# Fp32 states of a reservoir scan in a small buffer, copied on by GpSimd

## The chip, the cores and the metric

The kernel runs on one core of one Trainium2 chip. The metric is the time of one execution in device microseconds; three executions of the kernel before gave 607.97, 608.24 and 609.96 us, median 608.24 us. Everything said of where that time goes is read from one profiled execution.

## What is computed

The input is x, 8 batches of 512 tokens, 64 channels, 2 signals. First comes a token mixer of four attentions of head width 8 per batch, then a layer norm, and then the part that this change touches: a reservoir (an echo state network) that walks over the 512 tokens one after the other, for all 8 batches at once, with 256 states each.

```
h  = tok(x)                                       # 4 attentions a batch -> (8, 512, 128)
x_norm = ln(layernorm(h)); xin = x_norm @ W_in.T  # (512, 8, 256)
def res_step(prev, xt):                           # 512 steps, each needs the one before
    new = tanh(xt + prev @ W_res.T)
    new = 0.95 * new + 0.05 * prev
    return new
h = h + readout(res_states) * gate + readout(ssm_states) * (1 - gate)
h = h + layernorm(h)                              # the FFN stage adds nothing else for this width
```

The state-space branch (ssm_states) is a scan without a matrix and does not depend on the reservoir.

## The kernel before

The kernel is one program with an instruction list for each engine, written out by hand. Its order does not come from a scheduler: every engine's list is the loop below, and semaphores tie the lists together.

The 512 tokens are 32 bodies (`i`) of 16 steps (`t`). The reservoir keeps y = tanh(.) instead of the blended state, and carries what the pre-activation of the step before has left. In one step

- ScalarE waits for `pre_ready` and reads 16 values per partition (2 halves of the 256 states by 8 batches) from PSUM three times: L687 writes tanh in fp16 (`y16`), L688 writes tanh in fp32 into the state tensor `ys` (semaphore `acted`), L690 writes the scaled carry `kp` in fp32 (`kp_ready`).
- VectorE subtracts the fp16 part: L1096 makes `y_lo` from `ys` and `y16`, L1100 makes `kp_lo`, the low part of the carry (`kp_lo_ready`).
- TensorE multiplies: L1533 res_hi by y16 (4 matmuls), res_lo by y16 (4), L1540 the carry's high part, in most steps a filler L1544 of 112 columns, then L1533 res_hi by y_lo (4), and L1548 the carry's low part, which releases `pre_ready` of the next step. Behind it stand pads (L1583) and work of the attention.

Bodies 0 to 23 (`FIRST_DECAY` is 24) run beside the attention. In every body one attention tile of the 32 is worked on: after step `t` of the scan `tiles_at` calls `work` with p = t, t + 16 and t + 32 for three tiles. On VectorE p = 1 to 4 is a maximum over 512 scores (L978, from PSUM), and p = 10, 12, 14 and 16 are the low parts of the probabilities (L1010, both inputs in SBUF); p = 16 is step 0 of the next body. GpSimd in these bodies has only two short instructions a body, L503 and L510, for the norm.

`ys` holds the states as 16 rows (half and batch) of 128 tokens, so the 16 values of one token lie 512 bytes apart (256 in the last quarter, where a row is 64 tokens). Later a running sum over tokens (`one_row` L1198, `two_rows`, `two_halves`, with `carry_in` at a border) turns y into the blended state in place, and the readout multiplies it.

Of the kernel before, what the change touches and what calls it, by code (L numbers as in the profile page):

```python
# [28 lines left out]
B, L, C = 8, 512, 64  # L29
D = C // 8  # L30
P = 128
# [4 lines left out]
NH = H // P  # L36
STEPS = 16
BODIES = L // STEPS
# [22 lines left out]
def build(nc, x, w_wall, w_mats, w_rows, out):  # L61
    ctx = ExitStack()
    with ctx:
        def sb(name, shape, dt=F32):
            return ctx.enter_context(nc.sbuf_tensor(name, shape, dt))

        def sem(name):
            return ctx.enter_context(nc.semaphore(name))
# [91 lines left out]
        h_last, gate_last = last[:, 0, :, :], last[:, 1, :, :]  # L160


        y16 = sb("y16", [P, NH * B], F16)
        y_lo = sb("y_lo", [P, NH * B], F16)
        kp = sb("kp", [P, NH * B])
# [96 lines left out]
        xd_ready = sem("xd_ready")  # L262
        y16_ready = sem("y16_ready")
        acted = sem("acted")
        kp_ready = sem("kp_ready")
        lo_ready = sem("lo_ready")
        kp_lo_ready = sem("kp_lo_ready")
# [45 lines left out]
        def tile_q(j):  # L313
            return j // B

        def tiles_at(work, p, newest):
            for lag in range(3):
                j = newest - lag
                if 0 <= j < NT:
                    work(p + STEPS * lag, j)  # L320
# [28 lines left out]
        FIRST_DECAY = NT - AHEAD + 1  # L349
# [5 lines left out]
        HALF = P // 2  # L355
# [16 lines left out]
        def span_of(n):  # L372
            return P if n < L - P else P // 2

        def states(n):
            first = n - n % span_of(n)
            return ys[:, first * PER_ROW:(first + span_of(n)) * PER_ROW].rearrange("p (r t) -> p r t", t=span_of(n))

        def state(n):
            return states(n)[:, :, n % span_of(n)]  # L380

        def sums(m, j):
            if j < FULL:
                return states(tile_q(j) * P)[:, m * B + j % B, :]
            first = L - P + (j - FULL) // (B // 2) * HALF
            row = m * B + (j - FULL) % (B // 2) * 2
            return states(first)[:, row:row + 2, :].rearrange("p r t -> p (r t)")
# [66 lines left out]
        def _(pool):  # L454
            g = nc.gpsimd
# [44 lines left out]
            def norm_root(j):  # L500
                pool.wait_ge(stat_ready, j + 1)
                small_j = small[:, j % 2, :]
                g.tensor_tensor(small_j[:, 2:4], small_j[:, 0:2], minus_half[:, :].to_broadcast([P, 2]), ALU.pow).then_inc(norm_ready, 1)  # L503

            def gate_scale(j):
                pool.wait_ge(norm_ready, j + 1)
                if j > 1:
                    pool.wait_ge(gate_raw, j - 1)
                small_j = small[:, j % 2, :]
                g.tensor_scalar(small_j[:, 4:5], small_j[:, 0:1], small_j[:, 2:3], small_j[:, 3:4], ALU.mult, ALU.mult  # L510
                                ).then_inc(gscale_ready, 1)
# [25 lines left out]
            for j in range(AHEAD - 1):  # L537
                for a in range(NA):
                    low_part(j, a)
                norm_root(j)  # L540
                gate_scale(j)
            for i in range(FIRST_DECAY):
                for p in range(STEPS):
                    tiles_at(work, p, i + AHEAD)

            def readout(u, n, e, active, alone=False):
                def blend_ends(j):
# [55 lines left out]
        def _(act):  # L603
            a_ = nc.scalar
# [79 lines left out]
            def scan(t, i, r):  # L684
                act.wait_ge(pre_ready, i * STEPS + (t + 1))
                pre = PRE[t % 2][:, r, :, t // 2, :]
                a_.activation(y16[:, :].rearrange("p (m b) -> p m b", m=NH), pre, ACT.Tanh, scale=back).then_inc(y16_ready, 1)  # L687
                a_.activation(state(i * STEPS + t).rearrange("p (m b) -> p m b", m=NH), pre,  # L688
                              ACT.Tanh, scale=back).then_inc(acted, 1)
                a_.activation(kp[:, :].rearrange("p (m b) -> p m b", m=NH), pre, ACT.Copy, scale=keep_scale  # L690
                              ).then_inc(kp_ready, 1)
# [126 lines left out]
        def _(dve):  # L818
            v = nc.vector
            n = [0]  # L820
# [272 lines left out]
            def scan(t, i, r):  # L1093
                n = i * STEPS + (t + 1)
                dve.wait_ge(acted, n)
                v.tensor_tensor(y_lo[:, :], state(i * STEPS + t), y16[:, :],  # L1096
                                ALU.subtract).then_inc(lo_ready, 1)
                dve.wait_ge(kp_ready, n + 1)
                if i < FIRST_DECAY:
                    v.tensor_tensor(kp_lo[:, :].rearrange("p (m b) -> p m b", m=NH), kp[:, :].rearrange("p (m b) -> p m b", m=NH), kp_hi,  # L1100
                                    ALU.subtract).then_inc(kp_lo_ready, 1)
                else:
                    v.scalar_tensor_tensor(kp_lo[:, :].rearrange("p (m b) -> p m b", m=NH), PRE[t % 2][:, r, :, t // 2, :], setup[:, 24:25],
                                           kp_hi, ALU.mult, ALU.subtract
                                           ).then_inc(kp_lo_ready, 1)
# [77 lines left out]

            def carry_in(n):
                dve.wait_ge(keeps_set, 2)
                if n < L - HALF:
                    dve.wait_ge(sigma_ready, n // P * PER_ROW)
                else:
                    dve.wait_ge(sigma_half, PER_ROW)
                v.scalar_tensor_tensor(state(n), state(n - 1), KEEP, state(n), ALU.mult, ALU.add).then_inc(carried, 1)  # L1190

            def one_row(j, m):
                row, before = sums(m, j), 0.0
                if j >= B:
                    if m == 0:
                        dve.wait_ge(sigma_ready, (j - B) * NH + NH)
                    before = sums(m, j - B)[:, P - 1:P]
                v.tensor_tensor_scan(row, keep_row[:, :], row, before, ALU.mult, ALU.add).then_inc(sigma_ready, 1)  # L1198

            def two_rows(q, k):  # L1200
                dve.wait_ge(carried, 1)
                row = k % NH * B + k // NH * 2
                both = states(q * P)[:, row:row + 2, :].rearrange("p r t -> p (r t)")
                v.tensor_tensor_scan(both, keep_rows[:, :], both, 0.0, ALU.mult, ALU.add).then_inc(sigma_ready, 2)

            def two_halves(late, k):
                dve.wait_ge(carried, 2 + late)
                if late:
                    dve.wait_ge(lo_ready, L + 1)
                both = sums(k % NH, FULL + late * B // 2 + k // NH)  # L1210
                v.tensor_tensor_scan(both, keep_halves[:, :], both, 0.0, ALU.mult, ALU.add).then_inc(sigma_last if late else sigma_half, 2)
# [181 lines left out]
            for i in range(FIRST_READ, BODIES):  # L1393
                for t in range(STEPS):
# [4 lines left out]
                    n = (i - FIRST_READ) * 4 + t // 4  # L1399
# [464 lines left out]
```

## Time and profile before

| | |
|---|---|
| three executions | 607.97, 608.24, 609.96 us |
| span of the profiled execution | 606.7 us (the page gives no other time of its own; the median of the three runs is 1.5 us more) |
| PE, DVE, ACT, POOL busy | 93%, 86%, 71%, 33% |
| mean granted TensorE clock | 0.989 |

Three stretches follow each other: the attention alone to about 112 us, the scan beside attention (bodies 0 to 23) to about 447 us, and the scan beside the state-space branch and the readouts to about 584 us, with the last readouts behind it. A busy share says little here: TensorE is filled up with pads, and a matmul of 8 columns is booked with 0.17 us, though four of them start within 0.1 us. What counts is the step from one L687 to the next, and what released each instruction in it.

### The profile page before, as it was taken

The numbers are of one execution on the slowest core, as the hardware profiler recorded it, in microseconds if no ns is written. First come the engines' busy times: TensorE is split into PE (matmuls) and PEld (weight loads), VectorE is DVE, ScalarE is ACT, GpSimd is POOL, SyncE is SP. The second block draws the span as 40 slices with busy tenths as digits, with TensorE's granted clock in tenths as the row PEclk, the third lists the DMA queues.
The fourth block names the chain that finished last, engine by engine and source line by source line (L and its number), as shares of the span: only waits on it lengthen the run. The fifth ranks groups of instructions, "written<-read, shape, count | busy, mean of one in ns | idle before, by whom it ended". The sixth has DMA issues, their size and how long they took to land.

```text
span 606.7 us, 28900 instructions
## 1 busy us (share of the span) xinstructions
PE 565.8 (93%) x11372; PEld 465.7 (77%) x11372; DVE 518.9 (86%) x2287; ACT 432.4 (71%) x2266; POOL 202.3 (33%) x430
## 2 busy tenths in 40 slices
PE   6888788899999999999999999999999999999973
PEld 2555455788888888889888888888888888998862
DVE  6789987799988889888999999999778888889975
ACT  4687685577777777777777777777758677777764
POOL 2546355011100001110111111011100689898886
PEclk8999999999999999999999999999999999999997
DMA  6000000000000000000000000000000300000001
GB/s 221 2 2 1 2 1 2 3 4 4 4 3 4 3 4 3 3 4 4 4 4 4 4 4 4 4 3 4 2 4 2 73 19 18 19 21 16 20 15 31
DMA packets 8631, 8.33 MB, mean 14 GB/s; under 512 B 944, under 2 KB 7088, under 8 KB 8496
## 3 DMA queue, kind: packets, MB, share of 16 engines
q1 hardware_dynamic: 8208, 5.51, 3.3%
q8 instruction: 89, 1.46, 1.0%
q10 hardware_dynamic: 288, 0.99, 0.5%
q14 instruction: 46, 0.38, 0.2%
HBM read 3.35 MB, written 2.10 MB: 9 GB/s over the span
## 4 chain that ended last, share of the span: by engine, by line
PE 62%; POOL 24%; issue 9%; ACT 2%; DVE 1%; DMA 1%; POOLq 0%; SPq 0%; ACTq 0%
PE PS L1533 21%; PE PS L1583 14%; POOL prob_lo L498 4%; POOL r_dev L566 4%; PE PS L1554 4%; PE PS L1544 3%; POOL ln_small L576 3%; PE PS L1485 2%; PE PS L1492 2%; PE PS L1486 2%; PE PS L1548 2%; PE PS L1540 2%; POOL k L589 2%; PE PS L1460 2%; POOL k L552 2%
## 5 line engine op out<-in xcount | busy, mean ns | idle before, releaser
L687 ACT ACTIVATE y<-PS 128x16 f16<-128x16 f32 x512 | 93.7, 183 | 123.4 <-PE PS L1548 112.4
L1096 DVE TENSOR_TENSOR y_lo<-ys,y 128x16 f16<-128x16 f32 x512 | 97.2, 190 | 47.5 <-ACT ys L688 38.1
L1583 PE MATMUL PS<-ballast,ident 128*128 128x440 f16 (+7 forms) x614 | 135.8, 295 | 0.0
L1533 PE MATMUL PS<-y_lo,res_hi 128*128 128x8 f16 x2048 | 129.0, 169 | 3.5 <-DVE y_lo L1096 1.8
L1533 PE MATMUL PS<-y,res_hi 128*128 128x8 f16 x2048 | 127.4, 168 | 0.8 <-ACT y L687 0.7
L1533 PEld LDWEIGHTS PS<-y,res_hi 128*128 128x128 f16 x2048 | 96.4, 96 | 39.2 <-ACT y L687 19.2
L1533 PE MATMUL PS<-y,res_lo 128*128 128x8 f16 x2048 | 123.5, 166 | 0.0
L503 POOL TENSOR_TENSOR small<-small,minus_half 128x2 f32<-128x2 f32 x32 | 25.0, 782 | 291.5 <-DVE y_lo L1096 255.5
L688 ACT ACTIVATE ys<-PS 128x16 f32<-128x16 f32 x512 | 98.8, 193 | 0.0
L690 ACT ACTIVATE kp<-PS 128x16 f32<-128x16 f32 x512 | 98.4, 192 | 0.0
L1533 PEld LDWEIGHTS PS<-y_lo,res_hi 128*128 128x128 f16 x2048 | 85.8, 96 | 6.8 <-DVE y_lo L1096 5.4
L978 DVE TENSOR_REDUCE top<-PS 128x1 f32<-128x512 f32 x128 | 87.0, 684 | 4.5 <-PE PS L1460 4.3
L1548 PE MATMUL PS<-kp_lo,carry_id 128*128 128x16 f16 x512 | 87.5, 171 | 0.0
L1533 PEld LDWEIGHTS PS<-y,res_lo 128*128 128x128 f16 x2048 | 87.5, 96 | 0.0
L1540 PE MATMUL PS<-kp,carry_id_top 128*128 128x16 bf16 x512 | 86.5, 169 | 0.0
L640 ACT ACTIVATE prob<-PS 128x512 f32<-128x512 f32 x128 | 78.2, 617 | 1.5 <-PE PS L1472 1.3
L645 ACT ACTIVATE prob_hi<-PS 128x512 f16<-128x512 f32 x128 | 78.1, 617 | 0.0
L1010 DVE TENSOR_TENSOR prob_lo<-prob,prob_hi 128x512 f16<-128x512 f32 x96 | 65.5, 684 | 0.0
L1100 DVE TENSOR_TENSOR kp_lo<-kp 128x16 f16<-128x16 f32 x384 | 63.4, 165 | 0.0
L1544 PE MATMUL PS<-ballast,ident 128*128 128x112 f16 x276 | 57.8, 209 | 0.0
L1540 PEld LDWEIGHTS PS<-kp,carry_id_top 128*128 128x128 bf16 x512 | 49.0, 96 | 0.0
L1548 PEld LDWEIGHTS PS<-kp_lo,carry_id 128*128 128x128 f16 x512 | 48.9, 95 | 0.0
(239 smaller groups left out, 1468.0 us busy)
## 6 DMA issues: line engine op xcount, KB each, us to landing
ys<-in_x SPq DMA_DIRECT2D x8, 256.0 KB, 8.4
out<-gate_all SPq DMA_DIRECT2D x24, 64.0 KB, 1.5
mats<-in_mats ACTq DMA_DIRECT2D x1, 709.0 KB, 5.1
last<-h_all SPq DMA_DIRECT2D x4, 128.0 KB, 2.7
last<-gate_all SPq DMA_DIRECT2D x4, 128.0 KB, 2.5
out<-last SPq DMA_DIRECT2D x16, 32.0 KB, 1.9
rows<-in_rows ACTq DMA_DIRECT2D x1, 257.5 KB, 7.7
wall<-in_wall SPq DMA_DIRECT2D x1, 256.0 KB, 4.9
```

The lines of the kernel that those rows point to most:

```text
L640: a_.activation(prob[:, a, :], X[a], ACT.Exp, scale=e_of[j % B])
L645: a_.activation(prob_hi[:, a, :], X[a], ACT.Exp, scale=e_of[j % B]).then_inc(prob_ready, 1)
L687: a_.activation(y16[:, :].rearrange("p (m b) -> p m b", m=NH), pre, ACT.Tanh, scale=back).then_inc(y16_ready, 1)
L688: a_.activation(state(i * STEPS + t).rearrange("p (m b) -> p m b", m=NH), pre, ACT.Tanh, scale=back).then_inc(acted, 1)
L690: a_.activation(kp[:, :].rearrange("p (m b) -> p m b", m=NH), pre, ACT.Copy, scale=keep_scale).then_inc(kp_ready, 1)
L978: v.reduce_max(top[:, a:a + 1], X[a], AX_X).then_inc(top_ready, 1)
L1096: v.tensor_tensor(y_lo[:, :], state(i * STEPS + t), y16[:, :], ALU.subtract).then_inc(lo_ready, 1)
L1533: t_.matmul(dst[:, m, :], wts[:, k, m * P:m * P + P], st[:, k * B:k * B + B], start=False, stop=False, skip_group_check=True)
L1540: t_.matmul(dst, carry_id_top[:, :], kp_hi, start=False, stop=False, skip_group_check=True)
L1544: t_.matmul(PS[:, t % 2, 0:zeros], ident16[:, :], ballast[:, 0:zeros], start=False, stop=False, skip_group_check=True)
L1548: t_.matmul(dst, carry_id[:, :], kp_lo[:, :].rearrange("p (m b) -> p m b", m=NH), start=False, stop=True, skip_group_check=True).then_inc( ...
L1583: t_.matmul(at[:, 0:size], ident16[:, :], ballast[:, 0:size], start=False, stop=True, skip_group_check=True)
```

## The change

A buffer `y_body` holds two bodies of 16 tokens by 16 values, a token's 16 values side by side. In bodies 0 to 23 ScalarE's second tanh goes there instead of `ys`, and VectorE makes `y_lo` from it. GpSimd copies each body into `ys` in two halves of 8 tokens: the first half waits for VectorE's `kp_lo` of step 0 of the next body, the second for that of step 3. ScalarE waits at step 0 of body i (from 2 on) for the copies of body i - 2, and VectorE's running sums wait for the copies of the bodies that they read.

```diff
+        y_body = sb("y_body", [P, 2, STEPS, NH * B])
+        COLLECTED = FIRST_DECAY
+        def newest(t, i):
+            return y_body[:, i % 2, t, :] if i < COLLECTED else state(i * STEPS + t)
+        def collected(i, first, size):
+            at = i * STEPS % span_of(i * STEPS) + first
+            return (states(i * STEPS)[:, :, at:at + size],
+                    y_body[:, i % 2, first:first + size, :].rearrange("p t r -> p r t"))
+        def moved_for(n):
+            return 2 * min(n, COLLECTED)
 # gpsimd
+            def move_half(i, half):
+                to, kept = collected(i, half * 8, 8)
+                pool.wait_ge(kp_lo_ready, (i + 1) * STEPS + (0, 3)[half] + 2)
+                g.tensor_copy(to, kept).then_inc(states_moved, 1)
             for i in range(FIRST_DECAY):
                 for p in range(STEPS):
+                    if p in (0, 3) and i > 0:
+                        move_half(i - 1, p // 3)
                     tiles_at(work, p, i + AHEAD)
+            move_half(FIRST_DECAY - 1, 0)
+            move_half(FIRST_DECAY - 1, 1)
 # scalar, scan()
-                a_.activation(state(i * STEPS + t).rearrange("p (m b) -> p m b", m=NH), pre,
+                if t == 0 and 1 < i < COLLECTED:
+                    act.wait_ge(states_moved, moved_for(i - 1))
+                a_.activation(newest(t, i).rearrange("p (m b) -> p m b", m=NH), pre,
                               ACT.Tanh, scale=back).then_inc(acted, 1)
 # vector
-                v.tensor_tensor(y_lo[:, :], state(i * STEPS + t), y16[:, :],
+                v.tensor_tensor(y_lo[:, :], newest(t, i), y16[:, :],
...
             def carry_in(n):
+                dve.wait_ge(states_moved, moved_for(n // STEPS + 1))
             def one_row(j, m):
+                if m == 0 and j % B == 0:
+                    dve.wait_ge(states_moved, moved_for((tile_q(j) + 1) * B))
             def two_rows(q, k):
+                dve.wait_ge(states_moved, moved_for((q + 1) * P // STEPS))
             def two_halves(late, k):
+                dve.wait_ge(states_moved, moved_for(BODIES if late else (L - HALF) // STEPS))
```

GpSimd's list from the last tile before the scan (the two rows without lo_ready) into bodies 0 to 3, before; the names in brackets are the semaphores waited for:

```order
57 L503 TENSOR_TENSOR small<-small,minus_half 128x2 [waits stat_ready]
58 L510 TENSOR_SCALAR small<-small 128x1 [waits gate_raw,norm_ready]
59 L503 TENSOR_TENSOR small<-small,minus_half 128x2 [waits stat_ready,lo_ready]
60 L510 TENSOR_SCALAR small<-small 128x1 [waits gate_raw,norm_ready,lo_ready]
61 L503 TENSOR_TENSOR small<-small,minus_half 128x2 [waits stat_ready,lo_ready]
62 L510 TENSOR_SCALAR small<-small 128x1 [waits gate_raw,norm_ready,lo_ready]
```

And the same place now:

```order
57 L518 TENSOR_TENSOR small<-small,minus_half 128x2 [waits stat_ready]
58 L525 TENSOR_SCALAR small<-small 128x1 [waits gate_raw,norm_ready]
59 L518 TENSOR_TENSOR small<-small,minus_half 128x2 [waits stat_ready,lo_ready]
60 L525 TENSOR_SCALAR small<-small 128x1 [waits gate_raw,norm_ready,lo_ready]
61 L560 COPY ys<-y_body 128x16x8 [waits kp_lo_ready] x2
62 L518 TENSOR_TENSOR small<-small,minus_half 128x2 [waits stat_ready,lo_ready]
```

Two copies (x2 in the row) stand ahead of the two norm instructions in every body from 1 on, and two more behind those of body 23.

VectorE's list does not move. Around step 0 of body 4 (rows 497 and 498 are step 0) it stands now as follows, before with `ys` in place of `y_body` and other line numbers:

```order
495 L1122 TENSOR_TENSOR y_lo<-y_body,y 128x16 [waits acted]
496 L1126 TENSOR_TENSOR kp_lo<-kp 128x16 [waits kp_ready]
497 L1122 TENSOR_TENSOR y_lo<-y_body,y 128x16 [waits acted]
498 L1126 TENSOR_TENSOR kp_lo<-kp 128x16 [waits kp_ready]
499 L1036 TENSOR_TENSOR prob_lo<-prob,prob_hi 128x512 [waits pv_done,prob_ready]
500 L1122 TENSOR_TENSOR y_lo<-y_body,y 128x16 [waits acted]
501 L1126 TENSOR_TENSOR kp_lo<-kp 128x16 [waits kp_ready]
502 L1004 TENSOR_REDUCE top<-PS 128x1 [waits scored]
```

Nothing moved here; the first copy is released by row 498 and the instruction behind it is the low part of the probabilities, 128x512. Behind the `kp_lo` of step 3, which releases the second copy, stands the third maximum L1004 (L978 before).

## Rows read from the trace of the kernel before

**Rows 1.** The page: busy share in 40 slices of the span (9 is 90% or more)

```profile
PE   6888788899999999999999999999999999999973
```

**Rows 2.** Chain that ended last, 302.5 to 302.7 us: start, us, what

```profile
302.54 0.15 PE PS L1533 x4
302.69 0.03 PE PS L1548
```

**Rows 3.** Waits, 112 to 440 us: who waited for whom, us, times, longest

```profile
ACT y L687 <- PE PS L1548: 70.8, 161, 0.9
```

**Rows 4.** Timeline, 304.4 to 306.2 us: start, us, engine, line, operation

```profile
304.49 0.18 ACT L687 ACTIVATE y<-PS 128x16 f16<-128x16 f32 x1
304.57 0.19 ACT L688 ACTIVATE ys<-PS 128x16 f32<-128x16 f32 x1
304.63 0.19 ACT L690 ACTIVATE kp<-PS 128x16 f32<-128x16 f32 x1
...
304.79 0.18 DVE L1096 TENSOR_TENSOR y_lo<-ys,y 128x16 f16<-128x16 f32 x1 [0.34 <-ACT ys L688]
...
304.94 0.10 PEld L1544 LDWEIGHTS PS<-ballast,ident 128*128 128x128 f16 x1
...
305.03 0.17 PEld L1533 LDWEIGHTS PS<-y_lo,res_hi 128*128 128x128 f16 x4
...
305.14 0.17 PE L1548 MATMUL PS<-kp_lo,carry_id 128*128 128x16 f16 x1
...
305.35 0.18 ACT L687 ACTIVATE y<-PS 128x16 f16<-128x16 f32 x1
```

**Rows 5.** Timeline, POOL and DVE, 304.4 to 306.2 us and 276 to 277.2 us

```profile
304.97 0.68 DVE L1010 TENSOR_TENSOR prob_lo<-prob,prob_hi 128x512 f16<-128x512 f32 x1
...
305.08 0.81 POOL L510 TENSOR_SCALAR small<-small 128x1 f32<-128x1 f32 x1 [1.79 <-DVE y_lo L1096]
...
305.66 0.18 DVE L1096 TENSOR_TENSOR y_lo<-ys,y 128x16 f16<-128x16 f32 x1
...
276.45 0.34 POOL L510 TENSOR_SCALAR small<-small 128x1 f32<-128x1 f32 x1 [1.79 <-DVE y_lo L1096]
```

**Rows 6.** Timeline, PEld, 277.8 to 280.9 us: end of body 11

```profile
278.98 0.10 PEld L1544 LDWEIGHTS PS<-ballast,ident 128*128 128x128 f16 x1
279.01 0.19 PEld L1533 LDWEIGHTS PS<-y_lo,res_hi 128*128 128x128 f16 x4
```

**Rows 7.** Instructions on y_lo, kp_lo and ys, 112 to 440 us: ns min/median/max

```profile
L1096 DVE TENSOR_TENSOR y_lo<-ys,y x376: 167/180/184, 112.8 to 439.1; 128x16 f16<-128x16 f32 x188
...
L1100 DVE TENSOR_TENSOR kp_lo<-kp x376: 158/165/168, 112.9 to 439.2; 128x16 f16<-128x16 f32 x188
...
L688 ACT ACTIVATE ys<-PS x377: 192/193/197, 112.6 to 439.8; 128x16 f32<-128x16 f32 x189
```

**Rows 8.** Groups of instructions, ACT, 112 to 440 us: busy us, mean ns

```profile
L690 ACT ACTIVATE kp<-PS 128x16 f32<-128x16 f32 x377 | 72.4, 192 | 0.0
```

**Rows 9.** Groups of instructions by form, POOL, whole span: busy us, mean ns

```profile
L471 POOL CAST ident<-ident 128x128 f16<-128x128 f32 x1 | 0.3, 293 | 0.1
```

**Rows 10.** Timeline, 489.2 to 490.1 us

```profile
489.41 0.46 POOL L589 TENSOR_TENSOR k<-k 128x128 f32<-128x128 f32 x1
489.42 0.48 DVE L1096 TENSOR_TENSOR y_lo<-ys,y 128x16 f16<-128x16 f32 x1
```

**Rows 11.** Timeline, DVE, 294.3 to 296.6 us: steps 0 and 1 of body 13

```profile
294.53 0.16 DVE L1100 TENSOR_TENSOR kp_lo<-kp 128x16 f16<-128x16 f32 x1
294.61 0.68 DVE L1010 TENSOR_TENSOR prob_lo<-prob,prob_hi 128x512 f16<-128x512 f32 x1
...
295.47 0.68 DVE L978 TENSOR_REDUCE top<-PS 128x1 f32<-128x512 f32 x1
```

**Rows 12.** Timeline, DVE and POOL, 474 to 476.5 us

```profile
474.57 0.68 DVE L1204 TENSOR_TENSOR_SCAN ys<-keep_rows,ys 128x256 f32<-128x256 f32 x1
...
474.83 0.67 POOL L589 TENSOR_TENSOR k<-k 128x128 f32<-128x128 f32 x1
```

More of the change, by code:

```diff
@@ L264, in build @@
         acted = sem("acted")
+        states_moved = sem("states_moved")
         kp_ready = sem("kp_ready")
```

## The prediction

> **What bounds the kernel now.** The page's slices [rows 1] come first: TensorE is at 9 tenths from the ninth slice to the thirty-eighth, and the mean granted clock is 0.989. That looks like a TensorE bound, and the chain of waits says the same: it runs over TensorE's lines without a gap [rows 2]. It can't be taken at its word, since a matmul of 8 columns is booked with 0.17 us while its neighbour already runs, and pads fill every gap. The waits [rows 3] show the loop: ScalarE's first tanh (L687) waits for TensorE's last carry matmul 161 times.
>
> So I walk one step [rows 4]. L687 starts at 304.49, L688 at 304.57 (0.08 later) and ends at 304.76; y_lo starts 0.03 later and ends at 304.97; TensorE loads for y_lo 0.06 later, at 305.03, though its filler was loaded at 304.94; the carry's matmul starts at 305.14, ends at 305.31, and the next L687 starts at 305.35. That is 0.86 us, with nothing in it but hand-overs, ScalarE's fp32 tanh, VectorE's y_lo and TensorE's last five matmuls. The chain leads through exactly the write and the read that the change moves. 24 bodies of 16 such steps are 384.
>
> The covers are thin. VectorE in a loaded step has y_lo (0.10 to the next start), kp_lo (0.08) and a 0.68 us instruction: y_lo starts at 305.66 as prob_lo ends at 305.65 [rows 5]. But it may start earlier than that: kp_lo starts before y_lo has ended, so this is a near tie, with about 0.08 in reserve. TensorE has its filler loaded 0.09 ahead of y_lo [rows 4]; at the end of a body where TensorE itself is behind, the two loads are 0.03 apart [rows 6]. So it holds some 0.06 in reserve in a step with a filler, less in one without.
>
> **The change, part by part.**
>
> ScalarE's write. `ys` takes 193 ns at 512 bytes apart [rows 7], `kp` side by side takes 192 [rows 8], the same 16 values of fp32. That is 1 ns a step. Open is the distance from L687 to L688, 0.08, against 0.06 from L688 to L690 [rows 4]: if the scattered write caused it, 16 ns more would go. L690 behind the scattered write starts at the short distance, and L687 is the one that was woken by a semaphore, so I take 0 of these 16 and keep them for a rival.
>
> VectorE's read. `y_lo` 180 ns median, `kp_lo` 165 [rows 7], both tensor_tensor, 16 values, fp32 to fp16; the one reads 512 bytes apart, the other side by side. The difference, 15 ns, is the upper end. `y_lo` is woken by a semaphore and `kp_lo` follows its neighbour; the shortest y_lo in the same stretch takes 167, so scattering alone may cost as little as 2. I take 8, in the middle, as nothing pulls it to either side. With ScalarE's it is 9 ns a step (3 to 16).
>
> How many steps take it? Where TensorE is behind, as in [rows 6], y_lo earlier brings nothing: the last two steps of every fourth body and the first ones of the next. I count 32 such steps and leave 352 of 384, an estimate. Gain: 352 x 9 = 3.2 us (1.1 to 5.6).
>
> GpSimd's copies, 48 of 128 values a partition. The nearest rows are a dense cast of 128 values, 293 ns [rows 9], and L589, 128 values from two tensors, 0.46 us [rows 10]. Reading 64 bytes apart and writing runs of 32 bytes lies above the one; one input lies below the other. I take 400 (293 to 650).
>
> The second copy of a body waits for kp_lo of step 3. GpSimd starts about 0.11 after its releaser, as L510 does [rows 4, 5]. Behind this kp_lo VectorE runs a maximum from PSUM of 0.68 us, as in [rows 11], so the copy starts 0.19 into these 0.68 and is through 0.09 ahead of the next y_lo. Cost 0; from a length of 0.49 on it would meet y_lo, and the meetings would double.
>
> The first copy waits for kp_lo of step 0, and behind that stands prob_lo, two SBUF inputs, 0.68 us [rows 11], which begins before kp_lo has ended, so before the copy is released. The trace shows this meeting [rows 5]: L510, 0.34 alone, takes 0.81 behind the same prob_lo and ends at 305.89, 0.24 after it. L589 behind a running sum with two SBUF inputs takes 0.67 and ends at 475.50, 0.25 after it [rows 12]. So GpSimd is held until VectorE's instruction is nearly through, and then both GpSimd and the next y_lo want to read. For L510 y_lo lost nothing (0.18). For 128 values it can: y_lo that starts with L589 takes 0.48 and ends at 489.90, 0.03 after L589 [rows 10]. I price it so: the copy ends 0.24 after prob_lo if it is as long as L589, and 0.055 less for 400 ns, at 0.19; y_lo then ends at 0.22 instead of 0.18: 0.04 late. Between 0 (copy of 293) and 0.30 (y_lo at 0.48). It happens in bodies 1 to 23: 23 x 0.04 = 0.9 us (0 to 6.9). The copies in body 24 stand beside nothing that waits.
>
> The Trainium skill (SBUF — State Buffer, Who interferes with whom) says that GpSimd reads and VectorE instructions with two SBUF inputs share a port pair that the first takes for its whole instruction. The held L510 agrees. By it y_lo would wait for the whole copy; that result is in case 2 below. The same skill (GPSIMD Engine Reference, Performance pitfalls for Q7 kernels) gives 2.9 instead of 1.9 cycles an element for reads more than 8 bytes apart; at that page's rate of 1.2 GHz this adds an estimated 107 ns to a copy of 128, and no row here shows such a read.
>
> The new waits. ScalarE's, at step 0 of bodies 2 to 23, is for copies released at step 3 of the body before, 13 steps or 11 us earlier: nothing; behind it kp and all later ScalarE work would queue. VectorE's first running sum comes at step 6 of body 8, two steps behind the copy of step 3: nothing; if it waited, y_lo of step 7 would. L503 and L510 come at steps 9 and 12, behind both copies.
>
> **The sum.** -3.2 + 0.9 = -2.3 us. The profiled span is 606.7, so 604.4 in the span; with the 1.5 us between span and median, 608.2 - 2.3 = 605.9, told as 606.0.
>
> **Rivals.**
>
> 1. The scatter costs next to nothing: y_lo's 180 ns is the wake-up, as its minimum of 167 beside kp_lo's 165 suggests [rows 7]. Against it: only few of 376 are that short. Gain 352 x 3 = 1.1, copies 0.9: 608.0.
>
> 2. The gain is real and the first copy costs more than it: GpSimd gets to read behind prob_lo and y_lo of step 1 takes 0.48 instead of 0.18 as in [rows 10]. 23 x 0.30 = 6.9 against 3.2: +3.7, 611.9. From 0.14 a body on (3.2 / 23) the kernel is slower than before, from 0.22 on by more than 1.8 us. A milder form is that y_lo waits for the copy's end, 0.19 behind prob_lo, and then takes its full 0.18: 23 x 0.19 = 4.4, 609.4. Against both: y_lo behind L510 at 0.18 [rows 5] and y_lo ending only 0.03 behind L589 [rows 10]. The milder form is what the Trainium skill's rule above comes to.
>
> 3. The 16 ns between L687 and L688 also go: 25 ns a step, 352 x 25 = 8.8, copies 0.9: 600.3; with TensorE's reserve used up in part, 601.
>
> 4. TensorE becomes the bound. Its pads and fillers stay as long as they are, and where its reserve is under 9 ns the step stays at 0.86. With half the steps so, 1.6 gained, 0.9 lost: 607.5. For it: the pads are cut to the step; against it: the 0.09 ahead of y_lo.
>
> **Chances.** Forecast 0.42 (own range 604.3 to 607.7), case 1 0.20, case 2 0.17, case 3 0.12, case 4 0.09. Median runs tell 0.3%, 1.8 us, from no change: the borders are 606.4 and 610.1. Faster: 0.32 of the forecast, 0.12 of case 3 and 0.03 of cases 1 and 4: 0.47. Slower: 0.15 of case 2, most of it, and 0.05 of the rest, where two costs come together: 0.20. Same: 0.33. The range reaches case 3 and into case 2: 601.3 to 611.2.
>
> **What would show it.** y_lo's median at 170 to 174 in 112 to 440 us (180 or 178: case 1). L687 to L687 at 0.855 in the even steps; 0.84 with L688 0.064 behind L687 is case 3; 0.86 with y_lo's load more than 0.06 behind its end is case 4. The copies at 0.4 us at step 3 and 0.8 to 0.9 at step 0; y_lo of step 1 at 0.20 to 0.24 in bodies 1 to 23 and at 0.4 or more in case 2. The last stretch, from 447 us, as long as before. The forecast is wrong if the second copy also meets a y_lo, or if ScalarE waits for states_moved.

## The result, and the profile after

| | before | after |
|---|---|---|
| median time (us) | 607.92 (607.0 to 612.35, 20 runs) | 604.75 (603.5 to 608.87, 20 runs) |
| ratio, 95% interval | | 0.9947 (0.9935 to 0.9959) |
| profiled span (us), granted clock | 606.7, 0.989 | 602.7, 0.994 |
| a step in most of the scan, L687 or L711 to the next (ns) | 864 | 844 |
| step 1 of bodies 1 to 23 (ns) | 860 to 867, 890 in every fourth | 974 to 983, 940 to 947 in every fourth |
| bodies 1 to 23 together (us) | 320.61 | 317.34 |

The change makes the kernel 3.2 us faster in the medians (607.92 - 604.75) and 4.0 in the profiled spans. Inside it are two larger numbers of opposite sign: nearly every step got 20 ns shorter, and one step in sixteen got 112 ns longer (50 to 57 in every fourth body). Where the executions of one kernel fell into a fast and a slow group, as in one run below, the ratio is of the fast ones.

The page of the kernel after, its span, TensorE's slices and four groups (count, busy us, mean ns):

```profile
span 602.7 us, 28957 instructions
PE   7888888899999999999999999999999999999972
...
L716 ACT ACTIVATE kp<-PS 128x16 f32<-128x16 f32 x512 | 98.4, 192 | 0.0
L1122 DVE TENSOR_TENSOR y_lo<-y_body,y 128x16 f16<-128x16 f32 x384 | 70.0, 182 | 30.6 <-ACT y_body L714 26.1
...
L560 POOL COPY ys<-y_body 128x128 f32<-128x128 f32 x48 | 28.1, 584 | 117.9 <-DVE kp_lo L1126 110.6
L714 ACT ACTIVATE y_body<-PS 128x16 f32<-128x16 f32 x384 | 68.4, 178 | 0.0
```

TensorE's slices differ from [rows 1] by a tenth in three places and tell nothing. The mean of y_lo, 182, even looks worse than the 180 of [rows 7]. A mean over two populations hides both, and the copies' mean of 584 belongs to no copy at all. The query for the instructions on y_body, 112 to 440 us (ns min/median/max), tears them apart:

```profile
L714 ACT ACTIVATE y_body<-PS x380: 178/178/180, 113.3 to 439.6; 128x16 f32<-128x16 f32 x190
L1122 DVE TENSOR_TENSOR y_lo<-y_body,y x380: 160/176/313, 113.5 to 439.8; 128x16 f16<-128x16 f32 x190
L560 POOL COPY ys<-y_body x46: 391/594/794, 127.7 to 433.3; 128x128 f32<-128x128 f32 x46
```

Against [rows 7], the scattered write of 193 became 178, always, and the median y_lo of 180 became 176, with a maximum of 313 that was not there before. One ordinary step after (timeline, 301.4 to 302.5 us), to be laid beside [rows 4]:

```profile
301.49 0.18 ACT L711 ACTIVATE y<-PS 128x16 f16<-128x16 f32 x1
301.56 0.18 ACT L714 ACTIVATE y_body<-PS 128x16 f32<-128x16 f32 x1
...
301.77 0.17 DVE L1122 TENSOR_TENSOR y_lo<-y_body,y 128x16 f16<-128x16 f32 x1 [0.25 <-ACT y_body L714]
...
302.00 0.17 PEld L1564 LDWEIGHTS PS<-y_lo,res_hi 128*128 128x128 f16 x4
...
302.12 0.17 PE L1579 MATMUL PS<-kp_lo,carry_id 128*128 128x16 f16 x1
...
302.33 0.18 ACT L711 ACTIVATE y<-PS 128x16 f16<-128x16 f32 x1
```

All hand-overs are as before, to a nanosecond in the median. Only the write and the read on this path are shorter: 193 to 178 and 180 to 176, 19 of the 20 ns between 864 and 844.

The two meetings of body 13 (timelines of DVE and POOL, 293 to 297 us), first copy, then second:

```profile
293.27 0.17 DVE L1126 TENSOR_TENSOR kp_lo<-kp 128x16 f16<-128x16 f32 x1
293.35 0.69 DVE L1036 TENSOR_TENSOR prob_lo<-prob,prob_hi 128x512 f16<-128x512 f32 x1
293.50 0.79 POOL L560 COPY ys<-y_body 128x128 f32<-128x128 f32 x1 [2.63 <-DVE kp_lo L1126]
294.02 0.31 DVE L1122 TENSOR_TENSOR y_lo<-y_body,y 128x16 f16<-128x16 f32 x1
...
296.02 0.68 DVE L1004 TENSOR_REDUCE top<-PS 128x1 f32<-128x512 f32 x1
296.16 0.40 POOL L560 COPY ys<-y_body 128x128 f32<-128x128 f32 x1 [1.87 <-DVE kp_lo L1126]
296.69 0.18 DVE L1122 TENSOR_TENSOR y_lo<-y_body,y 128x16 f16<-128x16 f32 x1
```

The same copy takes 0.79 behind prob_lo and 0.40 beside a maximum that reads PSUM. It ends at 294.29, 0.25 after prob_lo, and y_lo ends at 294.33, 0.04 after the copy. The waits say that nothing else new is paid for: ScalarE has no row for states_moved, and the row of the copies is idle time of GpSimd, which nobody needs.

```profile
POOL ys L560 <- DVE kp_lo L1126: 110.6, 46, 4.0
ACT y L711 <- PE PS L1579: 77.2, 172, 1.1
```

Durations given to a nanosecond here and below are medians of an instruction's durations or of the distance between the starts of two L711, over the scan; "the scan" is bodies 1 to 23.

### The profile page after: what moved, and what is told of

It is laid out like the page before. It is cut to its first block, busy times and chain, and to the rows that moved or that the text cites. A ratio compares the mean times of both kernels' runs of the same rounds, so it can differ in the third digit from the quotient of the medians.

```text
span 602.7 us, 28957 instructions
## 1 busy us (share of the span) xinstructions
PE 562.6 (93%) x11372; PEld 460.0 (76%) x11372; DVE 517.5 (86%) x2287; ACT 432.6 (72%) x2266; POOL 230.3 (38%) x478
## 4 chain that ended last, share of the span: by engine, by line
PE 62%; POOL 24%; issue 9%; ACT 2%; DVE 1%; DMA 1%; POOLq 0%; SPq 0%; ACTq 0%
PE PS L1564 21%; PE PS L1614 14%; POOL prob_lo L513 4%; POOL r_dev L590 4%; PE PS L1585 4%; PE PS L1575 3%; POOL ln_small L600 3%; PE PS L1516 2%; PE PS L1523 2%; PE PS L1517 2%; PE PS L1579 2%; PE PS L1571 2%; POOL k L613 2%; PE PS L1491 2%; POOL k L576 2%
## 5 line engine op out<-in xcount | busy, mean ns | idle before, releaser
L711 ACT ACTIVATE y<-PS 128x16 f16<-128x16 f32 x512 | 93.7, 183 | 119.4 <-PE PS L1579 112.0
L1564 PE MATMUL PS<-y_lo,res_hi 128*128 128x8 f16 x2048 | 127.6, 168 | 3.3 <-DVE y_lo L1122 1.5
L1122 DVE TENSOR_TENSOR y_lo<-y_body,y 128x16 f16<-128x16 f32 x384 | 70.0, 182 | 30.6 <-ACT y_body L714 26.1
L1004 DVE TENSOR_REDUCE top<-PS 128x1 f32<-128x512 f32 x128 | 86.9, 684 | 5.1 <-PE PS L1491 4.9
L518 POOL TENSOR_TENSOR small<-small,minus_half 128x2 f32<-128x2 f32 x32 | 25.0, 783 | 151.1 <-DVE y_lo L1122 115.6
L560 POOL COPY ys<-y_body 128x128 f32<-128x128 f32 x48 | 28.1, 584 | 117.9 <-DVE kp_lo L1126 110.6
L714 ACT ACTIVATE y_body<-PS 128x16 f32<-128x16 f32 x384 | 68.4, 178 | 0.0
```

Of the source, the lines that this page charges most:

```text
L714: a_.activation(newest(t, i).rearrange("p (m b) -> p m b", m=NH), pre, ACT.Tanh, scale=back).then_inc(acted, 1)
L1004: v.reduce_max(top[:, a:a + 1], X[a], AX_X).then_inc(top_ready, 1)
L1122: v.tensor_tensor(y_lo[:, :], newest(t, i), y16[:, :], ALU.subtract).then_inc(lo_ready, 1)
L1564: t_.matmul(dst[:, m, :], wts[:, k, m * P:m * P + P], st[:, k * B:k * B + B], start=False, stop=False, skip_group_check=True)
```

## The experiments

Two theories stood after the result. Mine: the write and the read at a distance cost 15 and 5 ns on the path, and the first copy takes back 132 ns a body because it falls behind prob_lo. The rival: the gain has another cause (TensorE, the order of the work, the place of the new buffer), or the copies as such cost something in every place.

**The first copy one step later.** The copy waits for kp_lo of step 1, behind which stands a maximum.

```diff
-                pool.wait_ge(kp_lo_ready, (i + 1) * STEPS + (0, 3)[half] + 2)
+                pool.wait_ge(kp_lo_ready, (i + 1) * STEPS + (1, 3)[half] + 2)
...
-                    if p in (0, 3) and i > 0:
+                    if p in (1, 3) and i > 0:
```

> The first copy of a body is released by kp_lo of step 1 instead of step 0, the second stays at step 3; behind kp_lo of step 1 VectorE runs a maximum from PSUM. Theory: the 0.13 us that step 1 of bodies 1 to 23 is too long comes from the first copy meeting y_lo behind prob_lo; then it goes, 23 x 0.13 = 3.0 us, and y_lo of step 1 is back at 176 ns: 601.7 us, ratio 0.990 to before. Rival: y_lo of step 1 is held by something else in the buffer's turn-over (the copy only stands there): it stays at 307 ns or moves to step 2, and the time stays at 604.7.

Measured 602.44 us against 608.12, ratio 0.9905 (0.9892 to 0.9919), span 601.0. Step 1 is 845, the scan 314.79. Its timeline, 292.6 to 293.6 us:

```profile
292.75 0.68 DVE L1004 TENSOR_REDUCE top<-PS 128x1 f32<-128x512 f32 x1
292.90 0.39 POOL L560 COPY ys<-y_body 128x128 f32<-128x128 f32 x1 [3.47 <-DVE kp_lo L1126]
293.42 0.17 DVE L1122 TENSOR_TENSOR y_lo<-y_body,y 128x16 f16<-128x16 f32 x1
```

The meeting is the whole of the loss: 317.34 - 314.79 = 2.55 us, all of it in step 1. It is the better version of the kernel, and the base of the runs below that say so.

**No copies at all.** The copies and the waits for them are left out; the states of the first 24 bodies in `ys` are zeros, written once by GpSimd.

```diff
+            pool.wait_ge(kp_lo_ready, 4)
+            g.memset(ys[:, 0:6144], 0.0).then_inc(states_moved, 1)
...
-                        move_half(i - 1, p // 3)
```

> The copies and their waits are left out; the states of bodies 0 to 23 are missing from ys, which one memset on GpSimd in body 0 fills with zeros. Theory: the copies cost only the meeting at step 1, so this equals the kernel with the first copy at step 1: 601.7 us, step 0.844 in every body. Rival: a copy costs something beside the meeting (a slower y_lo or ScalarE write while it runs, the waits): then it is faster than that kernel by more than 0.3 us.

Measured 607.68, ratio 0.9995 (0.9984 to 1.0005): missed, and by my own edit. The one instruction put in place of the copies, a memset on GpSimd in body 0, held an instruction of VectorE (timeline, 115.6 to 121 us; the last row is the same instruction in the kernel with the copy at step 1, where it has nothing beside it):

```profile
115.67 5.22 POOL L563 MEMSET ys<- 128x6144 f32 x1 [7.20 <-DVE kp_lo L1122]
...
117.03 0.18 DVE L1118 TENSOR_TENSOR y_lo<-y_body,y 128x16 f16<-128x16 f32 x1
...
118.06 2.86 DVE L1006 TENSOR_SCALAR shift_rows<-top 128x4 f16<-128x4 f32 x1
```

```profile
118.04 0.17 DVE L1010 TENSOR_SCALAR shift_rows<-top 128x4 f16<-128x4 f32 x1
```

This tensor_scalar, with one SBUF input, ended 0.03 us after the memset, at 120.92. In the next run, which has the memset too, it took 2.83 us and ended 0.03 after it again. TensorE stood idle for 2.4 us until what depends on it was there, and step 6 took 3.53 us. In that idle time TensorE's granted clock fell to 0.50 (1.2 instead of 2.4 GHz), and it stayed there to 130.7 us, with steps of 1.16 to 1.29 us. So body 0 took 19.37 us instead of 13.81; without these 5.56 the time would be about 602.1, an estimate. The y_lo that ran beside the memset, with two SBUF inputs, took its 0.17 to 0.18: that becomes of use below. The scan took 314.76, against 314.79 with both copies beside a maximum: there they cost nothing.

**The write alone, and the read alone.** First ScalarE writes into y_body and VectorE reads a constant tensor 512 bytes apart in its place; then ScalarE writes into `ys` as before and VectorE reads zeros from y_body. Both are without copies, so the carry or the readouts get values that are not the reference's; the first has the memset of the run above in body 0. Both edits are shown against the changed kernel.

```diff
-                v.tensor_tensor(y_lo[:, :], newest(t, i), y16[:, :],
+                v.tensor_tensor(y_lo[:, :], y_far[:, :, (i * STEPS + t) % P] if i < COLLECTED else state(i * STEPS + t), y16[:, :],
```

```diff
-                a_.activation(newest(t, i).rearrange("p (m b) -> p m b", m=NH), pre,
+                a_.activation(state(i * STEPS + t).rearrange("p (m b) -> p m b", m=NH), pre,
```

> ScalarE writes the dense buffer, VectorE makes y_lo from a constant tensor whose 16 values lie 512 bytes apart, as ys has them; no copies, ys of bodies 0 to 23 set to zero. Theory: the write gives 15 ns of the 20 a step (193 to 178), the read 5 (180 to 175): step 0.849, y_lo 180, 350 x 5 ns above the kernel without copies: 603.5 us. Rival: the read's latency is what falls, and ScalarE's duration is only booked differently: step 0.86, 607.5 us.

> ScalarE writes ys as before, VectorE makes y_lo from the dense buffer, which holds zeros; no copies. Theory: only the read's 5 ns fall: step 0.859, 350 x 5 ns = 1.8 us under the kernel before: 606.2 us, ratio 0.997. Rival: with a dense read the whole 20 go: 601.7.

The write alone, then the read alone (112 to 440 us; mean ns of ScalarE's write, else ns min/median/max):

```profile
L712 ACT ACTIVATE y_body<-PS 128x16 f32<-128x16 f32 x374 | 66.6, 178 | 0.0
L1120 DVE TENSOR_TENSOR y_lo<-y_far,y x374: 168/180/189, 113.8 to 439.4; 128x16 f16<-128x16 f32 x187
```

```profile
L709 ACT ACTIVATE ys<-PS x378: 192/193/196, 113.0 to 439.3; 128x16 f32<-128x16 f32 x189
L1117 DVE TENSOR_TENSOR y_lo<-y_body,y x378: 161/176/177, 113.3 to 439.5; 128x16 f16<-128x16 f32 x189
```

With the write alone the step is 849 to 850 and the scan 316.14. Its time, 609.06 and ratio 1.0022 (1.0010 to 1.0035), where 603.5 was expected, holds the 5.7 us of the memset in body 0, which took 19.49; without them it would be about 603.4, an estimate. With the read alone the step is 858 to 859 and the scan 318.88; its time is 607.84, ratio 0.9993 (0.9981 to 1.0005), where 606.2 was expected. The scan gave the 1.7 us expected of it, the whole time did not show them. The profiled execution took 624.10 us, with a granted clock of 0.50 from 485 to 553 us; the scan lies ahead of that at full clock, but what lies behind can't be compared, so where the 1.7 us went stays open. The write gives 14 to 15 ns a step and the read 5; in the scan they give 4.5 and 1.7 us, and 5.8 together.

**How far apart is too far.** All three from the kernel with the first copy at step 1; y_body is widened (by 4 for 16 bytes, as shown, by 2 for 8), or laid out by rows (64 bytes apart).

```diff
-        y_body = sb("y_body", [P, 2, STEPS, NH * B])
+        y_body = sb("y_body", [P, 2, STEPS, NH * B, 4])
```

> As the kernel with the copy behind kp_lo of step 1, with the 16 values of a step 8 bytes apart. If every distance beyond side by side costs the same: ScalarE's write 193 ns, VectorE's y_lo 180. If cost comes only with larger distances: 178 and 175. The step goes with their sum (845 to 864).

> The kernel with the first copy behind kp_lo of step 1, with the 16 values of a step in y_body 16 bytes apart instead of side by side (they were 512 apart in the kernel before). Nothing else is changed. Theory A: every distance beyond side by side costs the same: ScalarE's write 193 ns, VectorE's y_lo 180, step 864, time 602.4 + 350 x 0.02 = 609. Theory B: the cost comes only with large distances, so at 16 bytes the write stays at 178 and y_lo at 175, step 845, time 602.4.

> The kernel with the first copy behind kp_lo of step 1, with y_body laid out as 16 rows of 16 steps: the 16 values of a step are 64 bytes apart, and GpSimd's copy reads runs of 8 values side by side instead of values 64 bytes apart. Theory A (every distance costs): write 193, y_lo 180, step 864, time 609. Theory B (only large distances cost): write 178, y_lo 175, step 845, time 602.4. For the copy alone: if reading 64 bytes apart is what makes it 0.39 us instead of the 0.29 of a dense cast, it falls to about 0.30 here; if its write in runs of 32 bytes or something else does, it stays at 0.39.

| distance (bytes) | write | y_lo | step | copy alone | time, ratio |
|---|---|---|---|---|---|
| 4 (side by side) | 178 | 176 | 845 | 392 | 602.44, 0.9905 |
| 8 | 180 | 175 | 847 | 399 | single run |
| 16 | 193 | 181 | 864 to 866 | 404 | 608.88, 1.0022 (1.0011 to 1.0033) |
| 64 | 191 | 179 | 861 | 295 | 606.97, 0.9981 (0.9971 to 0.9990) |
| 512 (before) | 193 | 180 | 864 | none | 607.9 |

Instructions on y_body, 112 to 440 us, at 8 bytes, at 16 and at 64:

```profile
L714 ACT ACTIVATE y_body<-PS x383: 179/180/185, 112.4 to 439.4; 128x16 f32<-128x16 f32 x192
L1122 DVE TENSOR_TENSOR y_lo<-y_body,y x383: 162/175/177, 112.6 to 439.6; 128x16 f16<-128x16 f32 x192
```

```profile
L714 ACT ACTIVATE y_body<-PS x375: 192/193/198, 113.3 to 439.2; 128x16 f32<-128x16 f32 x188
L1122 DVE TENSOR_TENSOR y_lo<-y_body,y x375: 170/181/186, 113.6 to 439.4; 128x16 f16<-128x16 f32 x188
```

```profile
L714 ACT ACTIVATE y_body<-PS x377: 191/191/195, 113.1 to 439.4; 128x16 f32<-128x16 f32 x189
...
L560 POOL COPY ys<-y_body x46: 291/295/297, 128.5 to 435.7; 128x128 f32<-128x128 f32 x46
```

Neither theory as I had put it: the price is all there from 16 bytes on and nearly nothing at 8. It comes with a step between 8 and 16 bytes, and 512 is no worse than 16. The run at 16 bytes also excludes the rival: it has the new buffer, the copies and their places, and every engine's list as the kernel with the copy at step 1, and with the distance alone changed the whole gain is gone. (The single run at 8 bytes took 608.28: TensorE's granted clock was 0.92 from 440 to 570 us, and bodies 24 to 30 took 125.16 us instead of 119.31, so only its scan, 315.30, is compared.) The Trainium skill (SBUF — State Buffer, Door 1: The DMA port swizzle) says that SBUF is accessed in lines of 16 bytes and that full speed needs at least two hits in a line. Two fp32 values at 8 bytes share a line, at 16 they don't; the trace agrees with it for ScalarE's write (180, 193) and VectorE's read (175, 181). No distance between 8 and 16 bytes was run.

**Why the row for a dense write was wrong.** The forecast had priced the dense write at kp's 192. First kp by Tanh instead of Copy (other values of kp, so other states), then kp ahead of y_body.

```diff
-                a_.activation(kp[:, :].rearrange("p (m b) -> p m b", m=NH), pre, ACT.Copy, scale=keep_scale
+                a_.activation(kp[:, :].rearrange("p (m b) -> p m b", m=NH), pre, ACT.Tanh, scale=keep_scale
```

> As the kernel with the copy behind kp_lo of step 1, with kp, the third ScalarE instruction of a step, computed by Tanh instead of Copy with the same scale and bias (this changes kp's values and so the states; the times do not depend on them). It writes 16 fp32 values side by side as y_body does. The forecast had taken kp's 192 ns as the price of a dense write. Theory A: 192 is the price of the function Copy with its bias from a tensor, and the dense write costs 178: kp by Tanh takes 178. Theory B: 192 comes from kp's place (its input in PSUM, its neighbour) and stays at 192.

> As the kernel with the first copy behind kp_lo of step 1, but ScalarE writes kp ahead of y_body in each step. It delays y_body and with it every step by the distance between two ScalarE instructions, some 0.06 to 0.08 us, so the time, about 602.4 + 370 x 0.07 = 628, is not the question; the durations are. The forecast took kp's 192 ns as the price of a dense write; it stayed 192 with Tanh for Copy (kp has no bias from a tensor, against what that expectation said). Theory A (the third in a row takes longer): kp in second place takes 178 and y_body in third 192. Theory B (it belongs to the instruction or its tensor): kp 192, y_body 178.

With Tanh kp stays at 192 (602.52 us, single run): the function isn't it. With the two exchanged (636.31 us, step 920, where I had expected 628), groups of the instructions on kp and on y_body:

```profile
L712 ACT ACTIVATE kp<-PS x349: 178/178/180, 113.4 to 439.8; 128x16 f32<-128x16 f32 x175
```

```profile
L716 ACT ACTIVATE y_body<-PS x349: 192/192/195, 113.5 to 439.8; 128x16 f32<-128x16 f32 x175
```

The numbers change places. Written side by side, the third activation in a row takes 192 and the second 178, whichever of the two it is. (Behind a write at a distance the third took 192 in the kernel before and 190 in three runs, with 16 and 64 bytes and with the read alone; a write at a distance in third place was not run.) So [rows 8] showed a dense write in third place and [rows 7] a scattered one in second, and two differences of 15 and 14 ns cancelled. Why the third takes longer isn't shown.

**What of the first copy holds y_lo.** All at step 0, as in the changed kernel; two with a shorter first copy (and a second one that takes the rest; shown is the one with 4 steps, the other has `half * 1` and `(1, 15)`), one with the copy's order turned round, so that GpSimd reads side by side and writes 512 bytes apart.

```diff
-                to, kept = collected(i, half * 8, 8)
+                to, kept = collected(i, half * 4, (4, 12)[half])
```

```diff
-            return (states(i * STEPS)[:, :, at:at + size],
-                    y_body[:, i % 2, first:first + size, :].rearrange("p t r -> p r t"))
+            return (states(i * STEPS)[:, :, at:at + size].rearrange("p r t -> p t r"),
+                    y_body[:, i % 2, first:first + size, :])
```

> As the changed kernel, but the first copy of a body (behind kp_lo of step 0) takes 1 of the 16 steps (16 values) instead of 8, and the second (behind kp_lo of step 3) 15. Theory A: the copy is held behind prob_lo, and its end, 0.25 us after prob_lo, does not depend on its length, since y_lo and the held copy share the way to SBUF from the same moment; then y_lo of step 1 stays at about 0.31 us and step 1 of bodies 1 to 23 at 976 ns, 132 ns over the others. Theory B: what holds y_lo is the copying itself, so with an eighth of the values little is left: the copy ends 0.05 to 0.1 after prob_lo, y_lo of step 1 takes 0.18 to 0.20 and the step 845 to 870. The second copy of 240 values would take about 0.7 us and could meet y_lo of step 4: up to 132 ns a body for that. Time: A 604.8, or up to 607.8 if the second copy meets y_lo too; B 602.4, or up to 605.4.

> As the changed kernel, but the first copy of a body takes 4 of the 16 steps (64 values) and the second 12 (192 values). Theory A (the end does not depend on the length): y_lo of step 1 at 0.31 us, step 1 at 976 ns. Theory B (the copying itself holds y_lo): about half of what is lost goes, y_lo of step 1 at 0.24, step 1 at 910. The second copy would take about 0.55 us, 0.06 more than the rest of the maximum it stands beside: y_lo of step 4 up to 0.06 late. Time: A 604.8 to 606.2, B 603.2 to 604.6.

> As the changed kernel (first copy behind kp_lo of step 0), but GpSimd goes through a copy in the other order: it reads its 128 values side by side and writes them 512 bytes apart, where the changed kernel reads 64 bytes apart and writes runs of 8. The runs so far: the first copy ends 0.070, 0.143 and 0.254 us behind prob_lo with 16, 64 and 128 values, and y_lo ends 0.036 behind the copy if that comes later than its own 0.176. Theory A (it is the read at a distance that costs, 99 ns in 128 values): the copy takes 0.29 to 0.30 alone and ends 0.15 behind prob_lo, y_lo of step 1 takes 0.20 to 0.21, the step 875, time 604.75 - 23 x 0.10 = 602.4. Theory B (a write at a distance costs the same or more): copy at 0.39 or more alone, y_lo of step 1 at 0.31 or more, the step 976 or more, time 604.75 or more.

| first copy | ends behind prob_lo | y_lo ends behind copy | y_lo | step 1 | time, ratio |
|---|---|---|---|---|---|
| 16 values | 0.070 | 0.088 | 176 | 844 | 602.17, 0.9917 (0.9897 to 0.9937) |
| 64 values | 0.143 | 0.036 | 197 | 866 | 603.10, 0.9920 (0.9903 to 0.9937) |
| 128 values | 0.254 | 0.036 | 307 | 976 | 604.75, 0.9947 |
| 128, read side by side | 0.269 | -0.09 | 197 | 867 | 603.50, 0.9931 (0.9903 to 0.9958) |

Timelines of DVE and POOL with 16 values (body 13) and with the order turned round (body 13):

```profile
290.97 0.69 DVE L1036 TENSOR_TENSOR prob_lo<-prob,prob_hi 128x512 f16<-128x512 f32 x1
291.11 0.61 POOL L560 COPY ys<-y_body 128x16 f32<-128x16 f32 x1 [2.62 <-DVE kp_lo L1126]
291.63 0.18 DVE L1122 TENSOR_TENSOR y_lo<-y_body,y 128x16 f16<-128x16 f32 x1
```

```profile
291.13 0.68 DVE L1036 TENSOR_TENSOR prob_lo<-prob,prob_hi 128x512 f16<-128x512 f32 x1
291.28 0.81 POOL L560 COPY ys<-y_body 128x128 f32<-128x128 f32 x1 [2.62 <-DVE kp_lo L1126]
291.80 0.20 DVE L1122 TENSOR_TENSOR y_lo<-y_body,y 128x16 f16<-128x16 f32 x1
```

Theory A of the first two, that the copy's end doesn't depend on its length, falls. From 16 to 64 to 128 values the end moves 1.5 and 1.7 ns a value, like that of the undisturbed second copies: 395 ns for 128, 501 for 192, 586 for 240, or 1.7 a value. Theory B held for 16 values; for 64 it had y_lo at 0.24 and the step at 910, where 197 and 866 came. Even the copy of 240 left y_lo of step 4 at its 176, and the run with 16 values can't be told from the one with the copy at step 1. The turned copy missed both of its theories by half: it is no shorter (403 alone, 0.269 behind prob_lo), and yet y_lo is back at 197. Its time can't be told from that of the changed kernel, as its interval holds 0.9947; its scan can, 315.12 us against 317.34.

What is measured is where each copy and each y_lo ends. In the changed kernel y_lo starts 0.03 us later in every fourth body and takes 277 ns instead of 307: it ends 0.035 behind the copy in both. Three readings follow; the first and the last are inferred from such ends. The held copy does nearly all but its elements while it is held, as 1.7 ns a value leaves only some 0.04 us of its end behind prob_lo; yet L510, with one value, ended 0.24 behind it in [rows 5], and why isn't shown. A write 512 bytes apart costs GpSimd as much as a read 64 bytes apart. And y_lo doesn't wait for GpSimd's writing, as it ends 0.09 ahead of the turned copy; what it waits for is then the reading, which in the turned copy is side by side.

The Trainium skill (SBUF — State Buffer, Who interferes with whom) says that a VectorE instruction with two SBUF inputs contends with a GpSimd instruction that reads SBUF and not with one that only writes it. The runs agree: y_lo beside the memset, which only writes, took 0.17 to 0.18, and behind prob_lo a quicker read gave 197 instead of 307 ns. That the port pair is taken for the whole instruction, which the prediction took from the Trainium skill too, does not fit y_lo: it ended 0.036 behind the one copy and 0.09 ahead of the end of the other, and took 0.176 where nothing held it.

## Why the prediction was right, and where its steps missed

The forecast was 606.0, faster; 604.75 was measured: -3.2 in the medians and -4.0 in the spans, where the sum said -2.3. The path was read rightly, from ScalarE's write over VectorE's read to TensorE, and so was the place of the loss. That the number came so near is in part luck: the gain was put at 3.2 us where 6.1 came, the loss at 0.9 where 2.55 came, and the two errors work against each other. Nearly all of the forecast's gain stood on the read, and three quarters of the measured one come from the write. Three of the terms were off, and a fourth was near:

- **ScalarE's write, 1 ns a step: mis-sized.** 15 was measured. The step that failed is the comparison of [rows 7] with [rows 8]: the two rows differed in distance and also in place among the three activations, and place was worth 14.
- **VectorE's read, 8 ns: near.** 4 or 5 (180 to 176 or 175), inside the 2 to 15 given.
- **The steps that take it, 352: too many.** 311 of 384 steps were 10 ns or more shorter with the first copy at step 1, and the bodies 0 to 23 gained 6.09 us together; 384 x 20 would be 7.7. A part of the rest sits where [rows 6] pointed, at the end of every fourth body and the start of the next: steps 14 and 15 (909 and 878) and steps 0 to 2 (879, 890, 883) gain 3 ns at most. The other part I had not counted: step 7 of every fourth body got longer (944 to 957), and in the other bodies step 6 gained only 9 and step 7 only 5.
- **The first copy, 0.04 us a body: mis-sized threefold.** 132 ns over the other steps in most bodies (112 over before), 50 to 57 over before in every fourth, 2.55 us in all, where 0.9 stood. Two steps failed. I took the copy to end 0.19 behind prob_lo, by the difference between its length and L589's; its length was right (0.39 for 0.40), but it ended 0.254 behind, as late as L589. And I let y_lo end at 0.22 by a rule from [rows 10]; it ended at 0.29, 0.036 behind the copy. That last 0.03 was read rightly, but applied to too early an end. What [rows 5] seemed to say, that y_lo loses nothing there, holds for an instruction that reads one value, and for a copy of 16 in the run above, and told nothing of 128.
- **The second copy, 0: right.** 0.40 us in a window of 0.54, as the copy starts 0.14 into the maximum and not 0.19. The cliff that I had put behind it, at 0.49, is further out: the copy of 240 values took 0.59, ended 0.05 behind the maximum, and y_lo still took its 176. By the 0.036 above it would have to end 0.12 behind it to be felt, an estimate.
- **The new waits, 0: right.** ScalarE shows no wait for states_moved; the last stretch, from body 24 on, took 119.30 against 119.63 us up to its last body.

The sum by the measured terms: -6.09 in bodies 0 to 23, +2.55, and -0.4 outside them (-0.33 in bodies 24 to 30, -0.84 behind them, +0.74 ahead of the scan), -3.98 against 602.70 - 606.68. The last two of these vary by as much from run to run (112.2 to 113.9 us ahead of the scan, 39.0 to 40.6 behind body 30), so they say nothing of the change. Of the signs that the prediction named, the copies came as told (0.40 and 0.79 us), and so did the last stretch. The step was 844, not 855, y_lo's median 176, not 170 to 174, and y_lo of step 1, 0.307, lay between the 0.20 to 0.24 of the forecast and the 0.4 of case 2.

Of the rivals, case 1 is excluded by the write (15) and the read (5). Case 2 was right that y_lo waits for the copy: its mild form had the copy's end and then y_lo's full 0.18, and 0.036 behind the end was measured; the loss did not outweigh a gain of 20 ns a step, where it was laid against 9. Case 3's number, 844 a step, came out, but not for its reason: L714 still starts 0.08 behind L711. Had I looked at the step alone, I would have taken case 3 as shown. Case 4, steps that stay as long as they were, happened in a few steps of every fourth body, as [rows 6] suggested.

The Trainium skill's price for GpSimd (GPSIMD Engine Reference, Performance pitfalls for Q7 kernels), an estimated 107 ns more for a copy of 128 values read at a distance, agrees with the runs: 390 to 395 at 64 bytes apart against 291 to 296 in runs of 8 values, 99 ns. The rate behind it doesn't: 2.9 cycles would be an estimated 2.4 ns a value, and the copies of 128, 192 and 240 values show 1.7.

## What to carry to other kernels

A row is a price only for an instruction in the same place: before two are compared for one property, see that they don't differ in a second one, such as their position in a row of back-to-back activations. Small fp32 tiles on a serial path should lie with at least two values in 16 bytes, and the copy that scatters them belongs on an engine off the path, beside an instruction that reads PSUM. If it has to stand behind one with two SBUF inputs, make it short, or let it read side by side: in these runs what held VectorE then was GpSimd's reading. And an experiment that leaves something out should put nothing in its place that is longer than what it took away, as the memset was.

## What was not expected of the hardware

- The third of three activations issued back to back, each of 16 fp32 values written side by side, takes 192 ns, the second 178, for both functions and both tensors tried.
- The price of a distance between fp32 values is a step between 8 and 16 bytes, 13 ns for 16 values written by ScalarE (180 to 193) and 6 for 16 read by VectorE (175 to 181), and is no larger at 64 and at 512.
- GpSimd's copy goes at 1.7 ns a value when it reads 64 bytes apart; behind VectorE's prob_lo, 16, 64 and 128 values end 0.07, 0.14 and 0.25 us after it, some 0.04 us and 1.7 ns a value.
- A GpSimd copy that reads side by side and writes 512 bytes apart takes as long as one that reads 64 bytes apart, but holds VectorE's y_lo 21 ns instead of 131.
- A memset on GpSimd held VectorE's tensor_scalar of 128x4, with one SBUF input, to 0.03 us behind its own end (2.86 us instead of 0.17), while VectorE's tensor_tensor with two SBUF inputs ran beside it at its 0.17 to 0.18.
